# A masked product over 41 MB of weights: loads of 13 chunks for two outputs, and a share of the masking on GpSimd

## The diff under test

A load now holds 13 chunks for 2 outputs, so there are 24 of them (12 for each half of the outputs) and a row in memory is 13 x 128 floats long. The mask is multiplied in two parts of a load, 7 and 6 chunks; in loads 3, 7, 11, 15 and 19 GpSimd multiplies the second part. TensorE takes a chunk with two matmuls, one for each output, of 128 moving columns. The last load comes in two transfers, split by chunks instead of by outputs.

```diff
-CG = 3
+CG = 13
 WG = GC // CG
+HALF_LOADS = S // 4 * WG
+LOADS = 2 * HALF_LOADS
+FIRST_CHUNKS = 7
+SHARED = tuple(range(3, LOADS - 1, 4))
 RING = 4
-SLOT = S // 2 * CG * P
+SLOT = 2 * CG * P
...
-            w_view = weight[:, 0:main, :].rearrange("e (p c) q -> p e (c q)", p=P)
+            w_view = weight[:, 0:main, :].rearrange("(f j i) (p c) q -> f i p j (c q)", f=2, j=2, p=P)
...
-            for n in range(2 * WG):
-                half, grp = n // WG, n % WG
+            for n in range(LOADS):
+                f, i, grp = n // HALF_LOADS, n // WG % (S // 4), n % WG
                 if n >= RING:
                     sp.wait_ge(w_used, n - RING + 1)
-                slot, e = ring_slot(n).rearrange("p (e k) -> p e k", e=S // 2), S // 2 * half
-                columns = slice(CG * P * grp, CG * P * (grp + 1))
-                if n < 2 * WG - 1:
-                    sp.dma_start(slot, w_view[:, e:e + S // 2, columns]).then_inc(w_landed[n % RING], 16)
+                slot, first = ring_slot(n).rearrange("p (j k) -> p j k", j=2), CG * P * grp
+                if n < LOADS - 1:
+                    sp.dma_start(slot, w_view[f, i, :, :, first:first + CG * P]).then_inc(w_landed[n % RING], 16)
                 else:
-                    for j in range(2):
-                        sp.dma_start(slot[:, S // 4 * j:S // 4 * (j + 1), :],
-                                     w_view[:, e + S // 4 * j:e + S // 4 * (j + 1), columns]
-                                     ).then_inc((w_landed[n % RING], end_landed)[j], 16)
+                    middle = FIRST_CHUNKS * P
+                    sp.dma_start(slot[:, :, 0:middle], w_view[f, i, :, :, first:first + middle]
+                                 ).then_inc(w_landed[n % RING], 16)
+                    sp.dma_start(slot[:, :, middle:CG * P], w_view[f, i, :, :, first + middle:first + CG * P]
+                                 ).then_inc(end_landed, 16)
...
         def _(pool):
+            pool.wait_ge(mask_landed, 32)
+            for n in SHARED:
+                pool.wait_ge(w_landed[n % RING], 16 * (n // RING + 1))
+                first, end = P * FIRST_CHUNKS, P * CG
+                w = ring_slot(n).rearrange("p (j k) -> p j k", j=2)[:, :, first:end]
+                m = mask_mem[:, CG * P * (n % WG) + first:CG * P * (n % WG) + end]
+                nc.gpsimd.tensor_tensor(w, w, m.unsqueeze(1).broadcast_to([P, 2, end - first]),
+                                        ALU.mult).then_inc(pool_masked, 1)
...
-                slot = ring_slot(n).rearrange("p (e k) -> p e k", e=S // 2)
-                if n < 2 * WG - 1:
-                    for k in range(CG):
-                        w = slot[:, :, P * k:P * (k + 1)]
-                        m = mask_mem[:, P * (CG * grp + k):P * (CG * grp + k + 1)]
-                        v.tensor_tensor(w, w, m.unsqueeze(1).broadcast_to([P, S // 2, P]),
-                                        ALU.mult).then_inc(masked, 1)
-                else:
...
+                slot = ring_slot(n).rearrange("p (j k) -> p j k", j=2)
+                for first, end in ((0, FIRST_CHUNKS), (FIRST_CHUNKS, CG)):
+                    if n == LOADS - 1 and first > 0:
+                        dve.wait_ge(end_landed, 16)
+                    if first > 0 and n in SHARED:
+                        continue
+                    w = slot[:, :, P * first:P * end]
+                    m = mask_mem[:, P * (CG * grp + first):P * (CG * grp + end)]
+                    v.tensor_tensor(w, w, m.unsqueeze(1).broadcast_to([P, 2, P * (end - first)]),
+                                    ALU.mult).then_inc(masked, 1)
...
-                def add_chunk(j, k):
-                    c = CG * grp + k
-                    return nc.tensor.matmul(
-                        summed(half, j), x_mem[:, B * c:B * (c + 1)], w[:, S // 4 * j:S // 4 * (j + 1), k, :],
-                        start=False, stop=(c == GC - 1))
...
+                for k in range(CG):
+                    before = sum(m < n for m in SHARED)
+                    if k == 0:
+                        pe.wait_ge(masked, 2 * n + 1 - before)
+                    if k == FIRST_CHUNKS and n in SHARED:
+                        pe.wait_ge(pool_masked, before + 1)
+                    elif k == FIRST_CHUNKS:
+                        pe.wait_ge(masked, 2 * n + 2 - before)
+                    c = CG * grp + k
                     for j in range(2):
-                        pe.wait_ge(masked, CG * n + j + 1)
-                        for k in range(CG):
-                            last = add_chunk(j, k)
+                        last = nc.tensor.matmul(bank(f)[B * j:B * (j + 1), P * i:P * (i + 1)], x_mem[:, B * c:B * (c + 1)],
+                                                w[:, j, k, :], start=False,
+                                                stop=(i == S // 4 - 1 and c == GC - 1))
                 last.then_inc(w_used, 1)
```

More of the change, by code:

```diff
@@ L221, in build @@
         rows_landed, rest_consts_landed = sem("rows_landed"), sem("rest_consts_landed")
-        end_landed = sem("end_landed")
+        end_landed, pool_masked = sem("end_landed"), sem("pool_masked")
         masked, w_used, h_summed, h_copied = sem("masked"), sem("w_used"), sem("h_summed"), sem("h_copied")
@@ L351, in _ @@
             move_half(0)
-            act.wait_ge(w_landed[(2 * WG - 1) % RING], 16 * ((2 * WG - 1) // RING + 1))
+            act.wait_ge(w_landed[(LOADS - 1) % RING], 16 * ((LOADS - 1) // RING + 1))
             act.wait_ge(end_landed, 16)
@@ L791, in _ @@
                             ALU.mult).then_inc(rest_masked, 1)
-            for n in range(2 * WG):
+            for n in range(LOADS):
                 grp = n % WG
                 dve.wait_ge(w_landed[n % RING], 16 * (n // RING + 1))
-                slot = ring_slot(n).rearrange("p (e k) -> p e k", e=S // 2)
-                if n < 2 * WG - 1:
-                    for k in range(CG):
-                        w = slot[:, :, P * k:P * (k + 1)]
-                        m = mask_mem[:, P * (CG * grp + k):P * (CG * grp + k + 1)]
-                        v.tensor_tensor(w, w, m.unsqueeze(1).broadcast_to([P, S // 2, P]),
-                                        ALU.mult).then_inc(masked, 1)
-                else:
[L803 to L810, removed]
+                slot = ring_slot(n).rearrange("p (j k) -> p j k", j=2)
[8 more added lines that the diff above has]
+                                    ALU.mult).then_inc(masked, 1)
+                if n == HALF_LOADS + 1:
                     half_stats(0)
-                if n == WG + 2:
+                if n == HALF_LOADS + 2:
                     row_scales(S // 4)
-                if n == WG + 3:
+                if n == HALF_LOADS + 3:
                     half_norms(0)
-                if n == WG + 4:
+                if n == HALF_LOADS + 4:
                     dve.wait_ge(consts_landed, 16)
@@ L1472, in turn_half @@
                 last.then_inc(half_turned, 1)
-            for n in range(2 * WG):
-                half, grp = n // WG, n % WG
-                w = ring_slot(n).rearrange("p (e c q) -> p e c q", e=S // 2, c=CG)
-                def add_chunk(j, k):
-                    c = CG * grp + k
-                    return nc.tensor.matmul(
-                        summed(half, j), x_mem[:, B * c:B * (c + 1)], w[:, S // 4 * j:S // 4 * (j + 1), k, :],
-                        start=False, stop=(c == GC - 1))
-                if n < 2 * WG - 1:
-                    for k in range(CG):
-                        pe.wait_ge(masked, CG * n + k + 1)
-                        for j in range(2):
-                            last = add_chunk(j, k)
-                else:
+            for n in range(LOADS):
+                f, i, grp = n // HALF_LOADS, n // WG % (S // 4), n % WG
+                w = ring_slot(n).rearrange("p (j c q) -> p j c q", j=2, c=CG)
+                for k in range(CG):
[6 more added lines that the diff above has]
+                        pe.wait_ge(masked, 2 * n + 2 - before)
+                    c = CG * grp + k
                     for j in range(2):
-                        pe.wait_ge(masked, CG * n + j + 1)
-                        for k in range(CG):
-                            last = add_chunk(j, k)
+                        last = nc.tensor.matmul(bank(f)[B * j:B * (j + 1), P * i:P * (i + 1)], x_mem[:, B * c:B * (c + 1)],
+                                                w[:, j, k, :], start=False,
+                                                stop=(i == S // 4 - 1 and c == GC - 1))
                 last.then_inc(w_used, 1)
-                if grp == WG - 1:
+                if n % HALF_LOADS == HALF_LOADS - 1:
                     pe.nop(nofuse=True)
                     nc.tensor.drain().then_inc(h_summed, 1)
-                if n == WG + 6:
+                if n == HALF_LOADS + 6:
                     turn_half(0)
```

## The program it belongs to

```python
def _L0_tok_ref(x, weight, bias, mask):      # x (64, 5000), weight (16, 5000, 128), mask (5000, 128)
    W = weight * mask[None, :, :]
    out = jnp.einsum('bg,egp->bep', x, W)    # (64, 16, 128)
    return out + bias[None, :, :]

h = _L0_tok_ref(x, L0_tok_weight, L0_tok_bias, L0_tok_mask)
h = h + _L0_attn_ref(_layernorm(h, axis=-1), ...)
h = h + _L0_ffn_ref(_layernorm(h, axis=-1), ...)
```

## Baseline

| | before |
|---|---|
| median of 3 runs | 906.56 us (906.39 to 908.48) |
| time of the profiled execution | 906.68 us |
| its span | 904.9 us |
| mean granted clock of TensorE | 0.853 |
| busy: PE, VectorE, ScalarE, GpSimd | 665.3, 654.2, 378.8, 496.8 us |
| loads of weights | 25 of 1,536 KB and 2 of 768 KB |

### Its profile

How to read it: one execution, slowest core, us unless ns; L and a number is a source line. 1 busy time by engine, 2 the same in 40 slices (tenths; PEclk the granted TensorE clock), 3 DMA queues, 4 the chain that set the end, 5 groups by cost and what they waited for, 6 DMA issues and landing times.

```text
span 904.9 us, 13635 instructions
## 1 busy us (share of the span) xinstructions
PE 665.3 (74%) x3986; PEld 515.7 (57%) x3986; DVE 654.2 (72%) x2990; ACT 378.8 (42%) x1435; POOL 496.8 (55%) x516
## 2 busy tenths in 40 slices
PE   2876888799797778687788888788877867453227
PEld 0111136677576657676676688677666756353226
DVE  3888976867988999587887878788876666481223
ACT  0000005545264557257554574655472572152225
POOL 0000000000177777777777777777777777777774
PEclk9999999979799999788889797897988577676658
DMA  9999982000033333333333333333333333333332
GB/s 341 373 373 373 373 318 83 1 1 2 18 104 103 104 100 105 105 103 105 105 104 105 106 105 103 105 102 104 107 105 104 107 102 104 105 105 105 105 107 79
DMA packets 55366, 118.97 MB, mean 131 GB/s; under 512 B 8947, under 2 KB 38011, under 8 KB 54907
## 3 DMA queue, kind: packets, MB, share of 16 engines
q0 software_dynamic: 24576, 67.14, 25.5%
q1 hardware_dynamic: 29996, 46.38, 14.7%
q10 hardware_dynamic: 720, 4.57, 1.3%
HBM read 117.01 MB, written 1.05 MB: 130 GB/s over the span
## 4 chain that ended last, share of the span: by engine, by line
POOL 27%; PE 23%; DVE 21%; issue 11%; ACT 9%; DMA 9%; SPq 1%; PEldq 0%; POOLq 0%; DVEq 0%; PEld 0%; ACTq 0%
POOL ring L327 27%; DMA ring<-weight 7%; PE ps L1602 5%; PE ps L1675 4%; PE ps L1570 4%; DVE ring L800 4%; ACT mask_mem L464 2%; PE ps L1664 2%; ACT eqk L389 2%; PE ps L1533 2%; PE ps L1654 1%; DMA ring<-table,idx_all 1%; DVE mask_mem L1032 1%; PE ps L1636 1%; DVE besti L963 1%
## 5 line engine op out<-in xcount | busy, mean ns | idle before, releaser
L327 POOL DMA_INDIRECT ring<-table,idx_all x512 | 496.6, 970 | 399.7 <-DVE idx_all L1006 243.6
L1675 PE MATMUL ps<-ring,mask_mem 128*128 128x128 f32 x992 | 139.9, 305 | 60.1 <-ACT mask_mem L464 59.9
L464 ACT ACTIVATE mask_mem<-fc_sb,val 128x128 f32<-128x128 f32 x496 | 151.2, 405 | 67.6 <-DVE val L1053 53.3
L1032 DVE SCALAR_TENSOR_TENSOR mask_mem<-ring,q_now 128x128 f32<-128x128 f32 x496 | 110.9, 287 | 86.7 <-DMA ring<-table,idx_all 86.1
L1675 PEld LDWEIGHTS ps<-ring,mask_mem 128*128 128x128 f32 x992 | 135.8, 221 | 65.0 <-ACT mask_mem L464 62.1
L1479 PE MATMUL ps<-ring,x_mem 128*64 128x512 f32 x312 | 87.1, 640 | 22.2 <-DVE ring L800 19.1
L800 DVE TENSOR_TENSOR ring<-ring,mask_mem 128x1024 f32<-128x1024 f32 x75 | 87.2, 1221 | 15.8 <-DMA ring<-weight 15.7
L389 ACT ACTIVATE eqk<-ps,nmax 128x64 f32<-128x64 f32 x256 | 76.4, 343 | 35.4 <-DVE nmax L864 35.4
L1602 PE MATMUL ps<-rhs_v,t8t 128*128 128x128 f32 (+1 forms) x512 | 73.3, 296 | 16.5 <-DVE t8t L933 9.2
L1602 PEld LDWEIGHTS ps<-rhs_v,t8t 128*128 128x128 f32 x512 | 69.9, 213 | 25.8 <-issue 14.2
L1479 PEld LDWEIGHTS ps<-ring,x_mem 128*64 128x64 f32 x312 | 17.8, 141 | 91.6 <-DVE ring L800 83.0
(11 more groups left out here) (154 smaller groups left out, 1095.2 us busy)
## 6 DMA issues: line engine op xcount, KB each, us to landing
ring<-weight SPq DMA_DIRECT2D x25, 1536.0 KB, 12.2
ring<-table,idx_all POOLq DMA_INDIRECT x512, 2.8
mats<-packed ACTq DMA_DIRECT2D x1, 2820.0 KB, 15.0
mask_mem<-mask SPq DMA_DIRECT2D x1, 2496.0 KB
ring<-weight SPq DMA_DIRECT2D x2, 768.0 KB, 10.9
x_mem<-x_t SPq DMA_DIRECT2D x1, 1248.0 KB
mats<-packed ACTq DMA_DIRECT2D x1, 845.0 KB, 4.5
fc_sb<-fconst ACTq DMA_DIRECT2D x1, 576.0 KB, 7.1
```

The source lines that it names most:

```text
L327: pool.indirect_dma_start(out=rows_got[:, s, :], out_offset=None, in_=table, in_offset=bass.IndirectOffsetOnAxis(ap=idx_all[:, t, s:s + 1] ...
L464: last = nc.scalar.activation(diag[:, m % 2, k, :], ident, ACT.Copy, scale=val[:, s:s + 1])
L1032: v.scalar_tensor_tensor(prod[:, k, :], rows_got[:, s, 0:P], 1.0, q_now[:, :], ALU.mult, ALU.mult, accum_out=xd[:, s:s + 1]).then_inc(dott ...
L1675: last = mm(bank(UP, 0, P), diag[:, m % 2, k, :], rows_got[:, s, P:2 * P], start=(s == 0), stop=(s == SLOTS - 1))
```

## Timing with the edit

The edit saved 0.74% of the run time.

The kernel after takes 900.9 us (median of 9 runs, 899.06 to 904.31); the kernel before took 907.02 us beside it. The ratio is 0.9926, with a 95% interval of 0.991 to 0.9942: faster by 0.74%, less than half of the 13 us that were forecast.

A forecast was written before the change was run, and what follows sets the result against it. The prediction took DMA, the weights' transfers, to set the pace where the change acts. From 906.6 us it took 13.5 us for faster transfers and 1.5 us at the stage's end, gave back 2, and forecast 893.5 us, range 888 to 902.

The forecast's parts named there:

- The rate: Weight transfers of the load stage: longer rows arrive at about 425 GB/s, 96 us instead of 110, 13.5 us less.
- GpSimd's share as relief of VectorE: Masking in the load stage: GpSimd takes five parts, 8.6 us off VectorE, leaving it 80 us for 24 loads.
- VectorE's 85 us with 96 us of transfers: Load stage: VectorE's masks with the half's statistics take some 85 us, below the 96 us of the weights, so VectorE follows.
- 74 ns a record: Matmuls of the load stage: 52 records of 74 ns make 3.85 us a load, just below the transfers' 4.0 us.
- The strongest way to slower: Load stage: weight loads not hidden behind short matmuls, 120 ns a record, end near 945 us; any slower outcome 0.07.
- The end of the stage: After the last weights land: one mask product and 24 matmul records against 5.5 us before, 1 to 2 us less.
- Sum: Whole kernel: 906.6 - 13.5 - 1.5 + 2 = 893.5 us.
- the term of 2 us that was given back: Load stage: 2 us lost to a PE late while its clock is cold and to GpSimd and VectorE hindering each other.

## Review

### Why the direction was right and the size was not

**Main cause of the outcome.** Rows of 6,656 B instead of 1,536 B raise the rate of the weights from 372 to 415 GB/s in a stage that the transfers bound; with the same kernel and rows of 1,536 and 2,048 B the rate was 376 GB/s and the time 0.26% above the kernel before. Of the 11 us that this is worth, 5.3 us were lost again in a dip of the transfers between 86 and 104 us, and GpSimd's part of load 15 made most of it: with that part alone back on VectorE the dip was 0.8 us and the ratio to before 0.9904, with no share on GpSimd at all 0.8 us and 0.9894, against 0.9926 for the change as made. The traces show the dip come and go; the 2 to 3 us of time that come back without it are less sure, as the intervals of these ratios overlap.

**The rate: right, a little too high.** Of the trace before, the prediction took transfers with longer rows as its measure. Forecast were 425 GB/s, from those transfers at 436 and 444; measured were 415. For 40.9 MB that is 98.6 us instead of 96.2, so 11.4 us less than before (40.9 MB at 372 GB/s are 109.9 us) instead of 13.5 us.

**GpSimd's share as relief of VectorE: the step that failed.** The prediction took 8.6 us off VectorE's work and gave back 2 us in all for GpSimd and VectorE hindering each other and for a TensorE whose clock is low after a wait. Measured were 5.3 us of dip and about 1 us more. VectorE's masks took 83.0 us with the share and 88.3 us without it, so 5.3 us were spared instead of 8.6, and another 3.2 us of that were lost in one small instruction of the statistics. In the trace the two engines take turns. In load 19 of the kernel after, GpSimd starts at 101.57 us beside a mask of VectorE that ends at 103.56, and ends at 106.85: 3.3 us behind it. In load 15 it starts at 80.28, VectorE's mask ends at 81.19, and GpSimd ends at 84.49, again 3.3 us later; VectorE's next instruction, of four elements a partition, was shown with 3.40 us and ended with it. So a part that spares VectorE about 1.7 us can hold it up for 3.3 us. Where VectorE waits for the next load, most of that is hidden: after its own part of load 3 it waits 2.06 us for load 4 anyway, and then its two masks of load 4 are shown with 4.79 us instead of 3.69, until GpSimd ends; the transfers lost nothing there (415 GB/s from 32 to 50 us). In load 15 VectorE had lost time to the statistics of the first half, and there it hurt.

The Trainium skill has this rule, in "SBUF — State Buffer", section "Who interferes with whom": a VectorE instruction with two inputs in SBUF contends with a GpSimd instruction that reads SBUF, and the ports that they share are an exclusive lock, so that the one that comes second is blocked. The trace agrees: in load 19 GpSimd's part ends 3.3 us after the mask of VectorE beside which it started, and with the weights in short rows a VectorE product of two inputs and four elements a partition was shown with 3.40 us while GpSimd worked. The instruction that waited 3.40 us in load 15 has one input and scalars; the section says of this kind that it can contend, under conditions on its operands, and the trace shows that it did.

**Checking sums instead of order.** The prediction compared VectorE's 85 us with 96 us of transfers and stopped there. But a load can only be issued when the one four before it has been used. VectorE needs 3.69 us for a load, which comes every 4.1 us; statistics and row scales and a wait of 3.2 us fell on two loads in a row, TensorE stood still for 5.9 us and went on at a granted clock of 0.50, its lower level, load 15's slot was loaded again only at 94.50 us, and the queues ran empty. Without GpSimd's part there TensorE stood still for 2.65 us, and the queues lost 0.8 us. The cold TensorE alone does not make the dip: with no share on GpSimd its granted clock fell as well, to 0.51 from 84.80 to 88.00 us, with load 15's part alone back on VectorE it stayed at 1.00, and the loss was 0.8 us in both. In the kernel after it came on top of the wait: against no share at all the slot was loaded again 5.1 us later (94.50 and 89.41 us), 3.9 us because load 15's matmuls began later (88.67 and 84.81) and 1.2 us because they were still slower.

**TensorE: right.** For a matmul of 128 columns 74 ns a record were forecast from another stage; 52 records took 3.20 us, 61.5 ns each, at a granted clock of 1.00. The strongest way to slower, that weight loads don't hide behind such short matmuls and a record takes 120 ns, did not come.

**The end of the stage: right in sign.** Forecast were 1 to 2 us less behind the last landing; measured are 123.88 - 119.10 = 4.8 us against 129.80 - 124.18 = 5.6 us, 0.8 us less. The matmuls at the very end are quick, but VectorE is not ready: when load 22 lands at 114.84 us, it still has two loads of 3.69 us to mask, and it ends at 122.14, 3 us behind the last landing.

**Sum.** Last weights: 11.4 us less by the rate, 5.3 us back by the dip, about 1 us back that I could not place, so 5.1 us. Behind them 0.8 us. From the second half's statistics on nothing changes between the two traces (775.1 and 775.2 us), though that stretch took 773.1 to 777.0 us in the experiments' traces. Together that is 5.9 us, and the two spans differ by 5.8. The forecast was 13 us (its own terms give 893.6 us and not 893.5): 2.1 us of the 7.1 us that are missing lie in the rate, 0.7 us in the end of the stage, and 4.3 us in the term of 2 us that was given back and measured 6.3.

### What to carry to other kernels

In a stage bound by transfers from memory, look at the length of the contiguous rows first, and take the rate to expect from another transfer of the same trace with rows of that length, rounded down. Before work is given to GpSimd, ask what VectorE does at that moment: here the share cost the transfers nothing where VectorE would have waited for a load, and hurt where VectorE was already late. When loads become larger with the ring's depth unchanged, follow one slot from landing to release through the worst stretch (here the statistics in the middle); averages over the stage don't show when the queue runs dry.

### What was not expected of the hardware

GpSimd's multiplication of 1,536 elements a partition by a mask took 3.3 us once it ran alone (3.42 us in the one record that began while VectorE was between two instructions), and the records of the kernel after show 4.21 to 5.28 us, with its waiting for VectorE inside (7.23 us in the run without the part of load 15). The waiting of the other side is inside too: a VectorE instruction of four elements that reads 3.40 us is not slow, it is blocked, and the page shows no idle time and no releaser for it.

Rows of 1,536 B against 6,656 B made 11.6% in rate (372 and 415 GB/s). The Trainium skill ("DMA: Bandwidth & Descriptors", section "Why small descriptors are slow (HBM only)") gives a fixed cost of about 3 cycles a packet beside one cycle for 32 B; an estimate from that cost alone, as the Trainium skill gives it, is 51/48 against 211/208, or 4.7%. The estimate leaves out the 32 B of descriptor metadata that this section of the Trainium skill names beside it. The measurement is more than twice the 4.7%, and it decides; why it is so much larger is not shown here.
